# Output projection per head pair inside the attention loop, and the context rounded ahead of the query

## The edit

`many_heads` now multiplies each pair's output by its rows of `w_out` inside the loop over the next pair. The sums are copied back by ScalarE, turned by four transposes and inverted as 16 numbers per partition; the two halves are projected without scaling at tiles 5 and 15, copied out by ScalarE, and VectorE scales and adds them to `x`, two blocks at a time, in tiles 7, 8, 9, 11, 16, 17, 20 and 24. The bias and the ternary weights are made in the loop too, and `join_heads` and the trip of the outputs through DRAM are gone. In `prepare` VectorE rounds the context before it takes up the query, and GpSimd's differences wait for the loads alone.

```diff
-            pool.wait_ge(ctx_ready, 1)
+            pool.wait_ge(ctx_in[0], 16)
             for c in range(KCH):
                 at, width = c * BANK, chunk_width(c)
+                if at + width > half:
+                    pool.wait_ge(ctx_in[1], 16)
...
-            dve.wait_ge(q_ready, 1)
-            dve.tensor_copy(g.q_hi[:, :], q[:, :]).then_inc(q_hi_ready, 1)
-            dve.wait_ge(q_hi_ready, 1)
-            dve.tensor_tensor(g.q_lo[:, :], q[:, :], g.q_hi[:, :].bitcast(F32), ALU.subtract)
             dve.wait_ge(ctx_in[0], 16)
             dve.tensor_copy(g.ctx_r[:, 0:half], g.ctxT[:, 0:half])
             dve.wait_ge(ctx_in[1], 16)
             dve.tensor_copy(g.ctx_tail[:, :], g.ctxT[:, TILES * P:NK])
             dve.tensor_copy(g.ctx_r[:, half:NK], g.ctxT[:, half:NK]).then_inc(ctx_ready, 1)
+            dve.wait_ge(q_ready, 1)
+            dve.tensor_copy(g.q_hi[:, :], q[:, :]).then_inc(q_hi_ready, 1)
+            dve.wait_ge(q_hi_ready, 1)
+            dve.tensor_tensor(g.q_lo[:, :], q[:, :], g.q_hi[:, :].bitcast(F32), ALU.subtract)
...
-    if i == 1 and b == 2 and p > 0:
-        return "spread", p - 1
+    if t == 3 and p > 0:
+        return "turn", p - 1
+    if t in (5, 15) and p > 0:
+        return "out", p - 1, t // 10
+    if i == 1 and b == 6 and not more:
+        return ("size",)
     if i == 1 and b == 5 and p + 2 < PAIRS:
         return "q", p + 2, 0
     return None
+
+
+ADD_TILES = {7: (0, 0), 8: (0, 1), 9: (0, 2), 11: (0, 3), 16: (1, 0), 17: (1, 1), 20: (1, 2), 24: (1, 3)}
...
-                event(work, **{"scalar" if work[0] == "last" else "vector": 1})
+                event(work, **{"scalar" if work[0] in ("last", "sums", "out") else "vector": 1})
...
+        def totals(p):
+
+            return den[:, p % 2, 0, 0:BANK]
+
+        def y_part(p):
+
+            return den[:, p % 2, 1, :].rearrange("p (b n) -> p b n", b=2)
...
-                    if p > 0 and c == 5:
-                        sp.wait_ge(aux_dve, after["spread", p - 1][1])
-                        sp.dma_start(g.o_dram[p - 1], o_raw[:, :, :].rearrange("p h n -> p (h n)")).then_inc(g.o_out, 16)
-            sp.wait_ge(aux_dve, after["spread", PAIRS - 1][1])
-            sp.dma_start(g.o_dram[PAIRS - 1], o_raw[:, :, :].rearrange("p h n -> p (h n)")).then_inc(g.o_out, 16)
...
-            def spread(p):
-                aux_free("spread", p)
-                pe.wait_ge(inverted, 4 * p + 4)
-                for h in range(HALVES):
-                    last = pe.matmul(aux[:, h, :], g.select[:, h, :], inverse[:, :], start=True, stop=True)
+            def turn_sums(p):
+
+                aux_free("turn", p)
+                for i in range(4):
+                    last = pe.transpose(aux[:, 0, i * P:(i + 1) * P], totals(p)[:, i * P:(i + 1) * P], g.ident[:, :])
                 last.then_inc(aux_full, 1)
 
+            def out_project(p, h):
+
+                aux_free("out", p, h)
+                pe.wait_ge(o_copied, 2 * p + 1 + h)
+                for i in range(4):
+                    for head in range(2):
+                        rows = slice(head * DH, (head + 1) * DH)
+                        last = pe.matmul(aux[:, head, i * P:(i + 1) * P], o_raw[rows, h, i * P:(i + 1) * P],
+                                         g.w_out[rows, p, :], start=True, stop=True)
+                last.then_inc(aux_full, 1)
+
+            def out_last():
+
+                pe.wait_ge(p_ready, GROUPS * PAIRS)
+                pe.wait_ge(o_copied, 2 * PAIRS)
+                for i in range(4):
+                    for head in range(2):
+                        rows = slice(head * DH, (head + 1) * DH)
+                        last = pe.matmul(s_banks[:, head, i * P:(i + 1) * P], o_raw[rows, 1, i * P:(i + 1) * P],
+                                         g.w_out[rows, PAIRS - 1, :], start=True, stop=True, skip_group_check=True)
+                last.then_inc(s_ready, 1)
+
+            def add_sizes():
+                aux_free("size")
+                pe.wait_ge(size_ready, 2)
+                pe.matmul(aux[:, 0, 0:2], g.ones[:, :], size[:, :], start=True, stop=True).then_inc(aux_full, 1)
...
             add_up(PAIRS - 1)
-            spread(PAIRS - 1)
+            turn_sums(PAIRS - 1)
+            out_project(PAIRS - 1, 0)
+            out_last()
...
+            def keep_sums(p):
+                act.wait_ge(aux_full, full["sums", p])
+                act.activation(totals(p), aux[:, 0, :], ACT.Copy).then_inc(aux_act, 1)
+
+            def keep_out(p, h):
+                act.wait_ge(aux_full, full["out", p, h])
+                if p > 0 or h > 0:
+                    act.wait_ge(x_added, 8 * p + 4 * h + 1)
+                act.activation(y_part(p), aux, ACT.Copy).then_inc(aux_act, 1)
...
+                    if work is not None and work[0] == "sums":
+                        keep_sums(p - 1)
+                    if work is not None and work[0] == "out":
+                        keep_out(p - 1, work[2])
+                    if p == PAIRS - 1 and t == 20:
+                        for i in range(2):
+                            act.activation(rise[:, i, :], g.w[:, i, :], ACT.Abs, accum_out=size[:, i:i + 1])\
+                                .then_inc(size_ready, 1)
...
+            keep_sums(PAIRS - 1)
...
-            def take_sums(p):
-                dve.wait_ge(aux_full, full["sums", p])
-                dve.tensor_copy(inverse[:, :], aux[:, 0, :]).then_inc(aux_dve, 1)
-                dve.wait_ge(aux_dve, after["sums", p][1])
-
-            def invert(part):
-                cols = inverse[:, part * P:(part + 1) * P]
-                dve.reciprocal(cols, cols).then_inc(inverted, 1)
-
-            def scale_output(p):
-                dve.wait_ge(aux_full, full["spread", p])
-                dve.wait_ge(o_copied, 2 * p + 2)
-                dve.tensor_tensor(o_raw[:, :, :], o_raw[:, :, :], aux, ALU.mult).then_inc(aux_dve, 1)
+            def invert(p):
+                dve.wait_ge(aux_full, full["turn", p])
+                dve.reciprocal(inverse[:, :, :], aux[:, 0, :].rearrange("p (i s k) -> p i s k", i=4, s=4)[:, :, :, 0])\
+                    .then_inc(aux_dve, 1)
+                dve.wait_ge(aux_dve, after["turn", p][1])
+                dve.tensor_scalar(inverse[:, :, :], inverse[:, :, :], g.gate[:, 0:1], None, ALU.mult).then_inc(inverted, 1)
+
+            def add_out(p, h, step):
+
+                dve.wait_ge(aux_act, after["out", p, h][0])
+                dve.wait_ge(inverted, p + 1)
+                dve.wait_ge(x_added, 1 + 8 * p + 4 * h + step)
+                for i in (0, 1) if step % 2 == 0 else (2, 3):
+                    x = g.x[:, 4 * h + i, :]
+                    last = dve.scalar_tensor_tensor(x, y_part(p)[:, step // 2, i * P:(i + 1) * P],
+                                                    inverse[:, i, 2 * h + step // 2:2 * h + step // 2 + 1], x,
+                                                    ALU.mult, ALU.add)
+                last.then_inc(x_added, 1)
+
+            def add_last(h):
+
+                if h == 0:
+                    dve.wait_ge(aux_full, full["out", PAIRS - 1, 0])
+                else:
+                    dve.wait_ge(s_ready, GROUPS * PAIRS + 1)
+                y = aux if h == 0 else s_banks
+                for head in range(2):
+                    dve.wait_ge(x_added, 1 + 8 * (PAIRS - 1) + 2 * h + head)
+                    for i in range(4):
+                        x = g.x[:, 4 * h + i, :]
+                        last = dve.scalar_tensor_tensor(x, y[:, head, i * P:(i + 1) * P],
+                                                        inverse[:, i, 2 * h + head:2 * h + head + 1], x, ALU.mult, ALU.add)
+                    last.then_inc(x_added, 1)
+
+            def add_bias():
+                dve.wait_ge(gate_ready, 1)
+                dve.tensor_scalar(g.b_out[:, :], g.b_out[:, :], g.gate[:, 0:1], None, ALU.mult).then_inc(bias_scaled, 1)
+                dve.wait_ge(bias_scaled, 1)
+                dve.tensor_tensor(g.x[:, :, :], g.x[:, :, :], g.b_out[:, :].unsqueeze(1).to_broadcast([P, QT, P]), ALU.add)\
+                    .then_inc(x_added, 1)
+
+            def ternary():
+
+
+                step = chain(dve, less_step)
+                dve.wait_ge(aux_full, full["size",])
+                dve.tensor_scalar(bound[:, 0, :], aux[:, 0, 0:2], 1.0 / (P * FF), 1e-8, ALU.mult, ALU.max).then_inc(aux_dve, 1)
+                dve.wait_ge(aux_dve, after["size",][1])
+                step(dve.tensor_scalar(bound[:, 0, :], bound[:, 0, :], 0.5, None, ALU.mult))
+                step(dve.tensor_scalar(bound[:, 1, :], bound[:, 0, :], -1.0, None, ALU.mult))
+                for i in range(2):
+                    step(dve.tensor_scalar(rise[:, i, :], g.w[:, i, :], bound[:, 1, i:i + 1], None, ALU.is_lt))
+                    step(dve.scalar_tensor_tensor(g.tern[:, i, :], g.w[:, i, :], bound[:, 0, i:i + 1], rise[:, i, :],
```

(147 more changed lines are left out.)

## The program it belongs to

```python
x = x + attention_1_head(layernorm(x), ctx)          # 1024 queries, 6404 keys, 128 wide
x = x + experts(layernorm(x))
# layer 1: 16 heads of 64
xn = layernorm(x) * ln_gamma + ln_beta
q = (xn @ w_q).reshape(B, SQ, 16, 64)
k, v = split(ctx @ w_kv)
attn = softmax(einsum('bhqd,bhkd->bhqk', q * SCALE, k))
out = einsum('bhqk,bhkd->bqhd', attn, v).reshape(B, SQ, 1024)
x = x + (out @ w_out + b_out) * tanh(gate)
# last stage: weights made ternary from their mean size
x = x + gelu(layernorm(x) @ ternary(W1).T + b1) @ ternary(W2).T + b2
```

## Where the time went without the edit

| what | value |
|---|---|
| median of 3 runs | 2396.41 us (2395.49 to 2399.0) |
| profiled execution, its own time | 2396.13 us |
| span in the profile | 2394.3 us |
| TensorE busy in the span | 96% |
| VectorE, ScalarE, GpSimd busy | 74%, 66%, 43% |
| one stretch of the loop, 1120 to 1360 us: TensorE, VectorE, ScalarE busy | 237.3, 193.1, 172.6 us of 240 |
| end of the last pair's weighted values | 2332.2 us |
| start of the layer norm of the last stage (L82) | 2365.6 us |
| eight transposes of 128 by 128 (L109) | 1.97 us |
| one multiply-add of 128x128 from the accumulator memory (L707), mean | 345 ns |
| one ScalarE copy of two banks, 128x1024 (L224) | 1.02 us |
| start of GpSimd's first step on the context (L171) | 25.3 us |
| the two loads of the context, from issue at 2.9 and 3.4 us to landing | 7.9 and 11.4 us |

### Its profile

How to read it: one execution, slowest core, us unless ns; L and a number is a source line. 1 busy time by engine, 2 the same in 40 slices (tenths; PEclk the granted TensorE clock), 3 DMA queues, 4 the chain that set the end, 5 groups by cost and what they waited for, 6 DMA issues and landing times. The chain is left out here.

```text
span 2394.3 us, 37986 instructions
## 1 busy us (share of the span) xinstructions
PE 2295.8 (96%) x12683; PEld 1232.2 (51%) x12683; DVE 1779.7 (74%) x3239; ACT 1577.7 (66%) x2230; POOL 1025.2 (43%) x901
## 2 busy tenths in 40 slices
PE   6899798989999999999999999999999999999996
PEld 3788695544444444444444444444444444444445
DVE  6788415868887878788878887788788888876563
ACT  5676335757776777677767776777677677765551
POOL 5100120015454545554545454455455545557880
PEclk9999899979999999999999999999999999999998
DMA  2000215510000000000000000000000000000002
GB/s 71 1 1 1 65 36 198 218 58 19 14 12 18 23 14 16 14 23 19 12 19 23 14 12 19 23 14 17 14 24 18 12 27 14 15 16 27 18 8 88
DMA packets 81757, 75.07 MB, mean 31 GB/s; under 512 B 4856, under 2 KB 65048, under 8 KB 81184
## 3 DMA queue, kind: packets, MB, share of 16 engines
q1 hardware_dynamic: 81568, 72.67, 9.3%
HBM read 41.71 MB, written 30.95 MB: 30 GB/s over the span
## 5 line engine op out<-in xcount | busy, mean ns | idle before, releaser
L1276 POOL TENSOR_TENSOR den<-den,p_ring 128x416 f32<-128x416 f32 (+1 forms) x800 | 948.5, 1189 | 824.0 <-ACT p_ring L1437 824.0
L1437 ACT ACTIVATE p_ring<-banks_d 128x1024 f32<-128x1024 f32 (+1 forms) x816 | 828.0, 1023 | 143.8 <-PE banks_d L1297 111.3
L1545 DVE TENSOR_TENSOR den<-den,p_ring 128x608 f32<-128x608 f32 (+1 forms) x800 | 824.3, 1040 | 39.4 <-ACT p_ring L1437 35.0
L1311 PE MATMUL banks_d<-p_ring,v 128*64 128x512 f32 (+1 forms) x3264 | 827.0, 610 | 0.0
L1521 DVE CUSTOM_DVE_ANT_0 rise<-banks_d,rise 128x512 f32<-128x512 f32 x672 | 462.5, 688 | 242.9 <-PE banks_d L1334 239.2
L1447 ACT ACTIVATE rise<-banks_d 128x512 f32<-128x512 f32 x672 | 400.8, 596 | 231.9 <-PE banks_d L1334 231.2
L1297 PE MATMUL banks_d<-q,kk 64*128 64x512 f32 x3264 | 532.3, 401 | 0.0
L1297 PEld LDWEIGHTS banks_d<-q,kk 64*128 64x128 f32 x3264 | 299.6, 185 | 99.7 <-ACT p_ring L1437 29.2
L1311 PEld LDWEIGHTS banks_d<-p_ring,v 128*64 128x64 f32 (+1 forms) x3264 | 182.7, 135 | 320.0 <-issue 239.7
L1297 PE MATMUL banks_d<-q,kl 64*128 64x512 f32 x1632 | 326.7, 390 | 0.0
L1334 PE MATMUL banks_d<-ahead,q 64*128 64x512 f32 x1344 | 305.8, 444 | 6.5 <-DVE q L1534 3.0
(11 more groups left out here) (257 smaller groups left out, 2237.3 us busy)
## 6 DMA issues: line engine op xcount, KB each, us to landing
v_scratch<-v_stage SPq DMA_DIRECT2D x100, 256.0 KB, 2.0
v<-v_scratch SPq DMA_DIRECT2D x96, 256.0 KB
o_scratch<-o_raw SPq DMA_DIRECT2D x8, 512.0 KB, 4.0
o_all<-o_scratch SPq DMA_DIRECT2D x8, 512.0 KB, 7.5
up<-in_c_fc SPq DMA_DIRECT2D x8, 256.0 KB, 2.8
down<-in_c_proj SPq DMA_DIRECT2D x8, 256.0 KB, 3.1
ctxT<-in_ctxT SPq DMA_DIRECT2D x1, 1602.0 KB, 11.4
ctxT<-in_ctxT SPq DMA_DIRECT2D x1, 1600.0 KB, 7.9
```

The costliest lines, as they stand in the source:

```text
L1276: pool.tensor_tensor(acc, acc, new, ALU.add).then_inc(den_pool, 1)
L1311: last = pe.matmul(o_banks[rows, h, :], v[0:keys, ci % VRING, t % 4, rows], p_ring[0:keys, G % RING, head * BANK:(head + 1) * BANK], start ...
L1437: act.activation(p_ring[0:keys, G % RING, :].rearrange("p (b n) -> p b n", b=2), s_banks[0:keys, 2 * h:2 * h + 2, :], ACT.Exp, scale=scale ...
L1545: dve.tensor_tensor(acc, acc, new, ALU.add).then_inc(den_vector, 1)
```

## Expected

The prediction took TensorE to bound the loop (237 of 240 us busy) and a serial chain to set the end behind it. It summed 2396.4 - 22 - 6.5 + 11.5 = 2379 us, with 2368 to 2389 holding 8 times in 10.

## Measured

Run time stayed within half a per cent, up by 0.21%.

The changed kernel took 2401.51 us (median of 20 runs, 2396.6 to 2407.4) beside 2397.81 us before (20 runs, 2395.15 to 2400.78): the ratio is 1.0021, 95% interval 1.0015 to 1.0026. It is slower by 0.2%, where 2379 us and a gain were forecast. The profiled execution's span is 2400.2 us, before 2394.3.

What follows compares the result with a forecast made beforehand.

Steps and rivals of the forecast that it cites:

- The first stage: First stage: VectorE casts the context before the query, GpSimd starts some 10 us earlier, first bound matmul at 22.6: 6.5 us saved.
- The part behind the loop: Behind the loop: a serial chain from the sums' matmuls at 2333.3 reaches the next stage at about 2343, saving 22 us.
- The jobs on TensorE: Loop, seven pairs: spreading (1.9) and wait (0.4) dropped; transposes 0.6, small matmuls 2.7, waiting 0.5 added: 1.5 us a pair, 10 in all.
- The last pair: Last pair in the loop: the ternary weights may hold it for 1.5 us, besides the 1.5 us a pair.
- The stated other side: Loop: two projections and VectorE's additions each stall the auxiliary banks; a pair loses 5 us, not 1.5, giving 2403; slower 0.04.

## Looking back

### Why the prediction was wrong

**The main cause.** The change gained about 30 us at the two ends of the kernel and lost 38 in the loop in the profiled executions; 24 of those 38 went away when the loop's multiply-adds on VectorE were left out. Without them, and with all else of the change in place, the kernel took 2378.05 us, 0.87% less than before; with them it took 2401.51, 0.21% more. The forecast was 2379 (2368 to 2389).

One thing has to be kept apart: in each profile TensorE's granted clock fell to 0.50, its lower level of 1.2 GHz, for 3.4 us at some changes of pair, which made such a pair 1.5 to 1.6 us longer. The 24 us have one such fall in them. Between pairs without a fall the additions cost 3.7 us a pair (236.2 with them, 232.5 without), 22 us over the six pairs.

**The step that failed.** The prediction listed for each pair what TensorE drops and gets, and gave the additions on VectorE no term of their own in the loop. It had a duration for one, 345 ns, from a multiply-add that reads the accumulator memory, and used it only behind the loop, where the additions took 0.29 us each. In the loop both inputs of a multiply-add lie in on-chip SBUF, and GpSimd adds its share of the softmax sums at the same time. An addition that started beside an idle GpSimd took 340 ns in the mean, one that started while a GpSimd instruction ran took 1167. Of the two additions of a tile at least one met GpSimd in all 56 tiles (in 54 one, in 2 both): 769 ns in the mean of 112, and some 1.43 us for two.

**That it is the meeting, not the work.** Cut from 128 to 8 columns, the two still took 1.18 us and the kernel 2392.81 us. With one reduction in place of the two, which reads a single buffer and took 0.68 us in all 56 tiles beside GpSimd, the kernel took 2377.77 us, as short as with nothing there. So VectorE has room for about 0.7 us in those tiles and not for 1.4. The same trace shows it in the other instructions: VectorE's own sums, with both inputs in SBUF, took 785 ns beside an idle GpSimd and 1257 beside a busy one (means of 396 and 404), while the maxima, with one input in the accumulator memory, took 690 and 687.

The Trainium skill says this in "SBUF — State Buffer", section "Who interferes with whom": the second SBUF input of a VectorE instruction comes through a read interface shared with GpSimd, and whoever holds it keeps it for a whole instruction. The trace agrees: each of the 58 long additions ends 0.15 us behind the GpSimd instruction that it met. The same section frees an instruction with at most one SBUF input from this, but only outside the two-port performance modes. The reductions agree, with 0.68 us in all 56. That one input alone does not free an instruction is seen in the same trace, at the step that multiplies the 16 inverted sums by the gate (one tensor in SBUF, and a number for each partition):

```profile
L1610 DVE TENSOR_SCALAR inverse<-inverse,gate x8: 234/752/755, 768.6 to 2364.3; 128x16 f32<-128x16 f32 x8
```

Behind the loop, beside an idle GpSimd, it took 0.23 us; the seven in the loop took 0.64 to 0.76, each ending 0.03 us behind the GpSimd instruction that it met. Whether it ran in a two-port mode, the trace does not show.

**How a late VectorE costs TensorE.** A maxima job holds an auxiliary bank until VectorE has read it, and TensorE's next job there waits. With the additions TensorE waited 7.6 us for maxima and 2.0 for key differences by the waits' records; without them, for neither. The loss itself, 23.7 us over pairs 1 to 6, is more than the 9.6 of these records. They count only time behind the end of the matmul before, and that end is modelled: matmuls that start 0.23 us apart are drawn 0.39 us long. The starts show the whole delay. The same place in pair 1, first with the additions, then without them (L1302 scores, L1339 maxima, L1316 weighted values):

```profile
790.05 0.41 PE L1302 MATMUL banks_d<-q,kl 64*128 64x512 f32 x2
790.63 0.50 PE L1339 MATMUL banks_d<-ahead,q 64*128 64x512 f32 x2 [0.17 <-DVE kl L1567]
791.06 1.94 PE L1316 MATMUL banks_d<-p_ring,v 128*64 128x512 f32 x8
```

```profile
790.34 0.41 PE L1302 MATMUL banks_d<-q,kl 64*128 64x512 f32 x2
790.58 0.41 PE L1339 MATMUL banks_d<-ahead,q 64*128 64x512 f32 x2
790.91 1.94 PE L1316 MATMUL banks_d<-p_ring,v 128*64 128x512 f32 x8
```

With the additions the maxima's matmuls start 0.58 us behind the scores' and not 0.24, so they come 0.34 us late, where the record has 0.17. Taken over pairs 3, 5 and 6, in which the clock fell in neither run, the steps from scores to maxima are 3.0 us a pair longer with the additions, and those from maxima to the weighted values 0.85: together all of the 3.7 us by which a pair is longer.

**What was right.** The first stage was forecast at 6.5 us saved: its end moved from 69.5 to 62.8, and that part alone took 2391.29 us, a ratio of 0.997, or 6.1 us less. The part behind the loop was forecast at 22: from the last exponential to the end it went from 65.6 to 42.2 us. The jobs on TensorE were forecast at 1.5 us a pair: without the additions a pair was 0.8 us longer (232.5 for 231.7, both without a fall of the clock). The projections cost less than taken, 1.1 us each, since the two heads' passes overlap. That the kernel without additions came within 1 us of the forecast is in part luck: the jobs cost less than forecast, and the last pair cost more.

**Smaller misses.** The last pair lost 7 us with or without the additions (from its first to its last exponential 188.1 us before, 195.5 after, 195.2 without the additions), where the forecast had 3. About half stands at the ternary weights: VectorE works at them from 2267.8 to 2276.3 us, 8.5 us where their steps took 5.7 behind the loop, and the three tiles behind lost 3.5. Some 3 of the 7 us go with the granted clock, which stood at 0.50 for two stretches of 3.4 us in this pair and was 1.00 throughout it before; one came behind the change of pair, the other at 2279.1 us, after TensorE had waited 1.72 us for an exponential that the ternary weights held up. Pair 0 lost 4.4 us in the changed kernel and 1.9 without the additions, of which it has none. The 2.5 between them are again the clock's: the low stretch that ends in pair 0 reached 6.6 us into it in the changed kernel's profile and 1.0 us in the other two. Likewise the stage of the first maxima took 148.1 us in the changed kernel's profile and 150.9 in the two others, where the clock fell twice more for 3.4 us within it. The 1.9 is the bias, which VectorE scales and adds in one of the first tiles: tile 3 is 1.8 us longer.

**The stated other side** was that projections and additions stall the banks, so that a pair loses 5 us and the time is 2403. That is near what came, 4.5 us a pair and 2401.5, but the additions made 3.7 us of it, and all the rest of the change 0.8. Slower had a chance of 0.04, although the trace before held a row that pointed there, VectorE's own sums with both inputs in SBUF (count, min/median/max ns):

```profile
L1545 DVE TENSOR_TENSOR den<-den,p_ring x800: 739/935/1669, 531.7 to 2329.7; 128x608 f32<-128x608 f32 x160
```

They took 785 ns in the mean beside an idle GpSimd and 1289 beside a busy one.

### What to carry to other kernels

Price a moved instruction by a row of the same form in the same stretch: with the same places of its inputs, and with the same engine working beside it. On VectorE look at whether both inputs lie in SBUF while GpSimd is at work; a row of the kernel before with two durations (here 785 and 1289 ns) already tells that. The small additions here were paid by TensorE, which waited for the next reader of the bank, and not by VectorE, which made them and had idle time left. And before a few us between two profiles are explained, see where the granted clock fell in each.

### What the runs showed of the hardware

A multiply-add of 8 columns took 0.21 us where GpSimd was idle or within 0.06 us of its instruction's end, and 1.03 to 1.08 us where it met the instruction earlier: most of its price was the wait. It works the other way too: in the first stage one of GpSimd's differences took 1.26 us at 12.95, and one that began while VectorE cast the context took 2.72, as this timeline of the changed kernel shows:

```profile
12.95 1.26 POOL L175 TENSOR_TENSOR diff<-ctxT 128x512 f32<-128x512 f32 x1
...
14.54 2.03 DVE L196 CAST ctx_r<-ctxT 128x3200 fp32r<-128x3200 f32 x1
...
14.96 2.72 POOL L175 TENSOR_TENSOR diff<-ctxT 128x512 f32<-128x512 f32 x1
16.48 1.23 DVE L198 COPY ctx_tail<-ctxT 128x4 f32<-128x4 f32 x1
17.62 1.82 DVE L199 CAST ctx_r<-ctxT 128x3204 fp32r<-128x3204 f32 x1
```

The copy of 4 columns between the casts took 1.23 us, 0.16 in the kernel before, where GpSimd was idle; a copy reads one tensor, so two inputs are not needed for such a meeting. GpSimd started 14 us earlier, and the stage still ended 6.7 us earlier.
